# Cross-attention and mixture-of-experts layer: wq, wk and bq loaded from ScalarE's queue, another order at the start, and q evicted by one ScalarE and one VectorE instruction

## The chip, the cores and the metric

One core of a Trainium2 chip runs the whole program. The metric is the device time of one execution in microseconds (us). Five engines work side by side, each through its own list of instructions: TensorE (PE; PEld is its weight load), VectorE (DVE), ScalarE (ACT), GpSimd (POOL) and SyncE (SP), which here only issues transfers. They wait for one another by semaphores written into the program.

## What is computed

A layer of four batches with 256 tokens of 128 features: cross-attention to a context of 1601 rows a batch, then a mixture of four experts of which two are kept per token. The change concerns the first half.

```python
kp = einsum('bsd,ed->bse', ctx, Wk)
vp = einsum('bsd,ed->bse', ctx, Wv) + bv
qp = einsum('bsd,ed->bse', layernorm(x), Wq) + bq
scores = einsum('bqd,bkd->bqk', qp, kp) / sqrt(128)
probs = softmax(scores, axis=-1)
x = x + einsum('bqd,ed->bqe', einsum('bqk,bkd->bqd', probs, vp), Wo) + bo
# then: x = x + experts(layernorm(x)), gates from the two largest router logits
```

## The kernel before

Wq and Wk are multiplied into one matrix (qk_w, with the bias folded into q_bias), so that q is made straight from the normalised x (xn) and meets the raw context. All operands of the scores are split into a high and a low part (ctxT_hi and ctxT_lo, q_hi and q_lo), and a score is the sum of three matmuls: high by high (L952), high by low (L953), low by high (L955). The 1601 context rows of a batch are transposed on TensorE in four groups, three of 512 rows and one of 65 (fill_ctxT, matmuls at L925); ScalarE evicts each group to ctxT_hi (L408), and VectorE subtracts that from the PSUM bank to get ctxT_lo (L626). x's two tiles of a batch are transposed at L909 (fill_xn1T), evicted to xn1T by ScalarE, and multiplied by qk_w at L916 (fill_q). take_q evicts q twice on ScalarE, to q_f in full precision (L420) and to q_hi (L421), and VectorE's q_low subtracts the two (L645).

There are eight query tiles of 128 tokens, two per batch. For each, the scores are made in two halves (score(t, h)), VectorE takes the row maxima (L605, L609), ScalarE the exponentials (L445), TensorE transposes the probabilities (L934) and multiplies them with the context. The experts follow, 32 units of three times three matmuls.

Results that leave TensorE go through four PSUM banks (transit0, transit1, acc0, acc1). The list `slots` names every result in the order in which TensorE makes them, and `banks` gives each the bank whose last use is longest ago. READERS says who evicts a result, "A" for ScalarE, "D" for VectorE, "AD" for first the one and then the other; before TensorE fills a bank anew, it waits for the last reader of the result that was there. The counters act_took and dve_took count evictions in the order of that list, and filled counts the results made.

Nothing schedules the instructions: each engine runs them as its part of the program has them. SyncE issues the loads one after the other: x of batch 0 (L286), wq (L287), wk (L288), bq (L289), the context of batch 0 in three parts (L282 to L284), the rest of x, the context of batch 1, and so on. TensorE starts with eight warm-up matmuls on zeros (L1036), then waits for wq, wk and bq and makes the product (L1040) and the bias column (L1041); then come x's transposes, group 0, q, and groups 1 to 3. ScalarE and VectorE evict in that order too.

## Time and profile before

| | us |
|---|---|
| median of three runs | 160.76 |
| lowest and highest | 159.97, 161.58 |
| profiled execution, span (its time apart from the span is not given) | 159.9 |
| TensorE busy | 145.5 |
| VectorE busy | 110.9 |
| ScalarE busy | 85.6 |
| GpSimd busy | 76.9 |

The span runs from the first to the last instruction of one profiled execution. A busy share is an average over parts that have different limits. Idle time is put down to whoever released the engine last. In rows with a name such as `ctxT_hi<-acc` the part ahead of the arrow is what is written, the part behind it what is read.

### The profile page before, as it was taken

The page shows a single profiled execution, that of the slowest core. Times are in us where ns is not written, and L with a number is a line of the kernel's source. Part 1 is how long each engine was busy: PE and PEld are TensorE (multiplying, and loading weights), DVE is VectorE, ACT ScalarE, POOL GpSimd, SP SyncE. Part 2 cuts the span into 40 slices and gives each one's busy share as a digit, 9 for nine tenths or more (in the row PEclk, how much of TensorE's full clock was granted, in tenths as well). Part 3 has the DMA queues.
Part 4 walks back from the last instruction along what each step waited for, and adds up shares of the span by engine and source line. Part 5 has one row for each costly group of instructions (what it writes and reads, how often), then busy time and mean ns, then how long its engine had stood idle before and what let it go on. Part 6 is the DMA issues. An engine that isn't in the chain of part 4 may idle for free.

```text
span 159.9 us, 2388 instructions
## 1 busy us (share of the span) xinstructions
PE 145.5 (91%) x789; PEld 122.8 (77%) x789; DVE 110.9 (69%) x243; ACT 85.6 (54%) x175; POOL 76.9 (48%) x66
## 2 busy tenths in 40 slices
PE   7896989999599995999695999999999999999981
PEld 7775768989489984988595878887778888888871
DVE  2168879579998799789497773486683646345673
ACT  3266596959246572548622455635555645555540
POOL 2201077005771066707888365636866546567600
PEclk9999999999959999999999999999999999999999
DMA  3989700000422004310000007000004302000001
GB/s 77 334 245 369 256 4 0 0 2 6 131 61 70 0 0 131 76 59 0 0 4 0 0 4 262 4 0 0 2 0 125 141 0 69 0 0 0 0 0 66
DMA packets 7365, 10.00 MB, mean 63 GB/s; under 512 B 1173, under 2 KB 5050, under 8 KB 7098
## 3 DMA queue, kind: packets, MB, share of 16 engines
q1 hardware_dynamic: 7354, 9.86, 19.2%
q8 instruction: 6, 0.10, 0.3%
q14 instruction: 5, 0.04, 0.1%
HBM read 9.31 MB, written 0.54 MB: 62 GB/s over the span
## 4 chain that ended last, share of the span: by engine, by line
PE 66%; DVE 20%; ACT 5%; issue 3%; DMA 2%; SPq 1%; DVEq 0%
PE scores L900 9%; PE scores L902 9%; PE scores L901 9%; DVE w_hi L651 5%; PE acc L977 5%; PE acc L900 5%; PE acc L901 5%; PE acc L902 5%; DVE probsT_lo L634 3%; PE transit L934 3%; DVE row_max L605 3%; PE scores L952 3%; PE transit L925 3%; PE scores L955 3%; PE scores L953 3%
## 5 line engine op out<-in xcount | busy, mean ns | idle before, releaser
L385 POOL TENSOR_TENSOR probsT_lo<-probs,probsT_hi 128x512 fp32r<-128x512 f32 x19 | 24.5, 1292 | 18.4 <-ACT probsT_hi L535 18.4
L900 PE MATMUL scores<-xn2T_hi,w_hi 128*128 128x512 f32 x64 | 26.1, 408 | 0.0
L820 DVE TENSOR_TENSOR probs<-scores,probs 128x512 f32<-128x512 f32 x20 | 13.8, 691 | 17.4 <-PE scores L902 10.1
L902 PE MATMUL scores<-xn2T_hi,w_lo 128*128 128x512 f32 x64 | 25.3, 395 | 0.0
L901 PE MATMUL scores<-xn2T_lo,w_hi 128*128 128x512 f32 x64 | 25.3, 395 | 0.0
L535 ACT ACTIVATE probsT_hi<-probs 128x512 fp32r<-128x512 f32 x20 | 12.7, 633 | 19.3 <-DVE probs L820 19.3
L327 POOL TENSOR_TENSOR rstd<-var_eps,neg_half 128x2 f32<-128x2 f32 x8 | 6.1, 760 | 33.6 <-DVE var_eps L585 33.6
L332 POOL TENSOR_TENSOR w_lo<-w_raw,w_hi 128x512 fp32r<-128x512 f32 x12 | 16.0, 1356 | 11.4 <-DVE w_hi L651 11.4
L529 ACT ACTIVATE probs<-scores 128x512 f32<-128x512 f32 x31 | 18.2, 592 | 2.1 <-PE scores L902 2.1
L605 DVE TENSOR_REDUCE row_max<-scores 128x1 f32<-128x1024 f32 (+1 forms) x16 | 15.4, 984 | 1.9 <-PE scores L955 1.7
L445 ACT ACTIVATE probs<-scores,neg_max 128x1024 f32<-128x1024 f32 (+1 forms) x16 | 14.8, 932 | 2.6 <-DVE neg_max L609 2.5
L385 POOL TENSOR_TENSOR probsT_lo<-ctx_sb,probsT_hi 128x512 fp32r<-128x512 f32 x9 | 11.8, 1307 | 7.5 <-ACT probsT_hi L535 7.5
L952 PE MATMUL scores<-ctxT_hi,q_hi 128*128 128x512 f32 (+1 forms) x32 | 12.6, 395 | 2.1 <-ACT probs L445 1.4
L902 PEld LDWEIGHTS scores<-xn2T_hi,w_lo 128*128 128x128 f32 x64 | 12.0, 188 | 2.9
L900 PEld LDWEIGHTS scores<-xn2T_hi,w_hi 128*128 128x128 f32 x64 | 12.0, 188 | 2.7
L901 PEld LDWEIGHTS scores<-xn2T_lo,w_hi 128*128 128x128 f32 x64 | 12.1, 188 | 2.4
L820 DVE TENSOR_TENSOR ctx_sb<-scores,probs 128x512 f32<-128x512 f32 x11 | 7.6, 691 | 8.1 <-ACT probs L529 4.8
L934 PE MATMUL transit<-ident,probs 128*128 128x128 f32 (+1 forms) x77 | 11.0, 274 | 0.6 <-DVE probsT_lo L634 0.5
L535 ACT ACTIVATE probsT_hi<-ctx_sb 128x512 fp32r<-128x512 f32 x11 | 6.9, 630 | 8.4 <-DVE ctx_sb L820 8.4
L900 PE MATMUL acc<-probsT_hi,w_hi 128*128 128x512 f32 x28 | 11.2, 402 | 0.0
L977 PE MATMUL acc<-probsT,ctx_sb 128*128 128x256 f32 (+1 forms) x40 | 11.1, 412 | 0.0
L901 PE MATMUL acc<-probsT_lo,w_hi 128*128 128x512 f32 x28 | 11.1, 395 | 0.0
(166 smaller groups left out, 345.3 us busy)
## 6 DMA issues: line engine op xcount, KB each, us to landing
w_raw<-in_L_ffn_w_dram SPq DMA_DIRECT2D x12, 256.0 KB, 3.0
ctx_sb<-in_ctx_dram SPq DMA_DIRECT2D x4, 512.0 KB, 5.7
ctx_sb<-gates_scratch SPq DMA_DIRECT2D x2, 1024.0 KB, 4.7
ctx_sb<-in_ctx_dram SPq DMA_DIRECT2D x4, 256.0 KB
out_dram<-x_sb SPq DMA_DIRECT2D x4, 128.0 KB, 1.9
x_sb<-in_x_dram SPq DMA_DIRECT2D x1, 384.0 KB, 5.9
ctx_sb<-in_ctx_dram SPq DMA_DIRECT2D x4, 32.5 KB
x_sb<-in_x_dram SPq DMA_DIRECT2D x1, 128.0 KB, 2.1
```

The lines of the kernel that those rows point to most:

```text
L332: nc.gpsimd.tensor_tensor(w_lo[:, e, which, :], w_raw[:, k % RAW, :], w_hi[:, e, which, :].bitcast(F32), ALU.subtract).then_inc(wl_ready, 1)
L385: nc.gpsimd.tensor_tensor(h_lo[:, n % 3, :], h_f[n % 3], h_hi[:, n % 3, :].bitcast(F32), ALU.subtract).then_inc(hl_done, 1)
L529: nc.scalar.activation(act_a[:, n % 2, :], a_ps[n % 2], ACT.Silu).then_inc(silu_done, 1)
L535: nc.scalar.activation(h_hi[:, n % 3, :], h_f[n % 3], ACT.Copy).then_inc(hh_done, 1)
L605: nc.vector.tensor_reduce(row_max[:, t, h:h + 1], scores[:, lo:hi], AXX, ALU.max).then_inc(dve_step, 1)
L820: nc.vector.tensor_tensor(h_f[n % 3], b_ps[n % 2], act_a[:, n % 2, :], ALU.mult).then_inc(h_done, 1)
L900: nc.tensor.matmul(dst, lhs_hi, rhs_hi, start=first, stop=False)
L901: nc.tensor.matmul(dst, lhs_hi, rhs_lo, start=False, stop=False)
L902: return nc.tensor.matmul(dst, lhs_lo, rhs_hi, start=False, stop=last)
L934: ins = nc.tensor.transpose(bank(s)[0:r, i * P:(i + 1) * P], probs[:, t % 2, c * P:c * P + r], ident[:, :])
L952: nc.tensor.matmul(scores[:, c0:c1], hi, ctxT_hi[:, b % 2, c0:c1], start=True, stop=False)
L977: ins = nc.tensor.matmul(acc[0][:, 0:S], ctx_sb[0:r, b, c, :], probsT[0:r, b % 2, c - SPLIT_C, :], start=(n == 0), stop=(n == NCH - 1))
```

## The change

Five things change together.

- wq, wk and bq are no longer issued by SyncE between x and the context, but by ScalarE ahead of its table load.
- The first context group is transposed ahead of x, and the second ahead of q. The list of slots, TensorE, ScalarE and VectorE all take this order.
- q is evicted by one ScalarE instruction, to q_hi; q_low then makes q_lo on VectorE from the PSUM bank with a scalar_tensor_tensor (bank plus q_bias minus q_hi). q_f and the semaphore q_split are gone, q's reader is "AD", and the scores wait on dve_took.
- The scale of the scores is applied to qk_w when it is evicted, and no longer to q.
- The identity matrix has a semaphore of its own (ident_ready), and consts_ready counts to 4.

```diff
-        READERS = {"qk_w": "A", ..., "xn1T": "A", "q": "A", "ctxT": "AD",
+        READERS = {"qk_w": "A", ..., "xn1T": "A", "q": "AD", "ctxT": "AD",
...
-        slots = [("qk_w",), ("xn1T", 0), ("ctxT", 0, 0), ("q", 0)] + [("ctxT", 0, g) for g in range(1, NG)]
+        slots = [("qk_w",), ("ctxT", 0, 0), ("xn1T", 0), ("ctxT", 0, 1), ("q", 0), ("ctxT", 0, 2), ("ctxT", 0, 3)]
...
             sp.dma_start(xs[:, 0], xv[:, 0]).then_inc(x0_loaded, 16)
-            sp.dma_start(wq_sb[:, :], wq).then_inc(wqk_loaded, 16)
-            sp.dma_start(wk_sb[:, :], wk).then_inc(wqk_loaded, 16)
-            sp.dma_start(bq_sb[:, :], bq.rearrange("(p o) -> p o", o=1)).then_inc(wqk_loaded, 16)
             load_ctx(0)
...
             def take_q(b):
                 s = ("q", b)
                 take(s)
-                if b >= 1:
-                    act.wait_ge(q_split, b)
-                nc.scalar.activation(q_f[:, :], bank(s)[:, 0:S], ACT.Identity, bias=q_bias[:, 0:1], scale=SCALE)
-                nc.scalar.activation(q_hi[:, b % 2, :], bank(s)[:, 0:S], ACT.Identity, bias=q_bias[:, 0:1],
-                                     scale=SCALE).then_inc(act_took, 1)
+                nc.scalar.activation(q_hi[:, b % 2, :], bank(s)[:, 0:S], ACT.Identity,
+                                     bias=q_bias[:, 0:1]).then_inc(act_took, 1)
...
+            act.dma_start(wq_sb[:, :], wq).then_inc(wqk_loaded, 16)
+            act.dma_start(wk_sb[:, :], wk).then_inc(wqk_loaded, 16)
+            act.dma_start(bq_sb[:, :], bq.rearrange("(p o) -> p o", o=1)).then_inc(wqk_loaded, 16)
             nc.scalar.preload_act_table(ACT.Exp)
...
-            nc.scalar.activation(qk_w[:, :], qk[:, 0:D], ACT.Copy).then_inc(act_took, 1)
+            nc.scalar.activation(qk_w[:, :], qk[:, 0:D], ACT.Copy, scale=SCALE).then_inc(act_took, 1)
...
             def q_low(b):
-                dve.wait_ge(act_took, takes(("q", b), "A"))
-                nc.vector.tensor_tensor(q_lo[:, b % 2, :], q_f[:, :], q_hi[:, b % 2, :].bitcast(F32),
-                                        ALU.subtract).then_inc(q_split, 1)
+                s = ("q", b)
+                dve.wait_ge(act_took, takes(s, "A"))
+                nc.vector.scalar_tensor_tensor(q_lo[:, b % 2, :], bank(s)[:, 0:S], q_bias[:, 0:1],
+                                               q_hi[:, b % 2, :].bitcast(F32), ALU.add,
+                                               ALU.subtract).then_inc(dve_took, 1)
...
                 if j == 0:
-                    pe.wait_ge(q_split, b + 1)
+                    pe.wait_ge(dve_took, takes(("q", b), "D"))
...
-            pe.wait_ge(consts_ready, 1)
+            pe.wait_ge(ident_ready, 1)
+            fill_ctxT(0, 0)
             fill_xn1T(0)
-            fill_ctxT(0, 0)
+            fill_ctxT(0, 1)
             fill_q(0)
-            for g in range(1, NG):
-                fill_ctxT(0, g)
+            fill_ctxT(0, 2)
+            fill_ctxT(0, 3)
```

TensorE's list at the start, from the warm-up matmuls to the first score matmul, stands so before (L909 transposes x, L925 the context, L916 makes q):

```order
L1036 MATMUL acc<-probs 128x128 x8
L1040 MATMUL transit<-wk_sb,wq_sb 128x128
L1041 MATMUL transit<-bq_sb,wk_sb 128x1
L909 MATMUL transit<-ident,xn 128x128 x2
L925 MATMUL acc<-ident,ctx_sb 128x128 x4
L916 MATMUL acc<-xn1T,qk_w 128x256
L925 MATMUL transit<-ident,ctx_sb 128x128 x8
L925 MATMUL acc<-ident,ctx_sb 128x65
L952 MATMUL scores<-ctxT_hi,q_hi 128x512
```

And so in the change:

```order
L1036 MATMUL acc<-probs 128x128 x8
L1040 MATMUL transit<-wk_sb,wq_sb 128x128
L1041 MATMUL transit<-bq_sb,wk_sb 128x1
L925 MATMUL transit<-ident,ctx_sb 128x128 x4
L909 MATMUL acc<-ident,xn 128x128 x2
L925 MATMUL acc<-ident,ctx_sb 128x128 x4
L916 MATMUL transit<-xn1T,qk_w 128x256
L925 MATMUL transit<-ident,ctx_sb 128x128 x4
L925 MATMUL acc<-ident,ctx_sb 128x65
L952 MATMUL scores<-ctxT_hi,q_hi 128x512
```

Group 0 has moved ahead of x, and one of the two groups behind q has moved ahead of it.

ScalarE's list from its first instruction to the last eviction of batch 0's context stands so before (ctxT_hi is a context group, 128x512 or the short one of 65):

```order
L468 ACT_TABLE_LOAD
L471 ACTIVATE q_bias<-transit 128x1
L472 ACTIVATE qk_w<-transit 128x128
L408 ACTIVATE xn1T<-transit 128x256
L408 ACTIVATE ctxT_hi<-acc 128x512
L420 ACTIVATE q_f<-acc,q_bias 128x256
L421 ACTIVATE q_hi<-acc,q_bias 128x256
L408 ACTIVATE ctxT_hi<-transit 128x512 x2
L408 ACTIVATE ctxT_hi<-acc 128x65
```

And so in the change:

```order
L461 DMA wq_sb<-in_L_xattn_Wq_dram 128x128
L462 DMA wk_sb<-in_L_xattn_Wk_dram 128x128
L463 DMA bq_sb<-in_L_xattn_bq_dram 128x1
L464 ACT_TABLE_LOAD
L467 ACTIVATE q_bias<-transit 128x1
L468 ACTIVATE qk_w<-transit 128x128
L404 ACTIVATE ctxT_hi<-transit 128x512
L404 ACTIVATE xn1T<-acc 128x256
L404 ACTIVATE ctxT_hi<-acc 128x512
L414 ACTIVATE q_hi<-transit,q_bias 128x256
L404 ACTIVATE ctxT_hi<-transit 128x512
L404 ACTIVATE ctxT_hi<-acc 128x65
```

Three loads stand ahead of the table load, two context groups ahead of q, and q is evicted once.

SyncE's first issues before:

```order
L286 DMA x_sb<-in_x_dram 128x256
L287 DMA wq_sb<-in_L_xattn_Wq_dram 128x128
L288 DMA wk_sb<-in_L_xattn_Wk_dram 128x128
L289 DMA bq_sb<-in_L_xattn_bq_dram 128x1
L282 DMA ctx_sb<-in_ctx_dram 128x1024
L283 DMA ctx_sb<-in_ctx_dram 128x512
```

And in the change:

```order
L285 DMA x_sb<-in_x_dram 128x256
L281 DMA ctx_sb<-in_ctx_dram 128x1024
L282 DMA ctx_sb<-in_ctx_dram 128x512
L283 DMA ctx_sb<-in_ctx_dram 65x128
L287 DMA x_sb<-in_x_dram 128x3x256
```

The context of batch 0 has moved up by three places, and all later loads with it.

## Rows read from the trace of the kernel before

**Rows 1.** Page, part 1 (busy us, share, instructions) and part 4 (chain by engine).
```profile
PE 145.5 (91%) x789; PEld 122.8 (77%) x789; DVE 110.9 (69%) x243; ACT 85.6 (54%) x175; POOL 76.9 (48%) x66
...
PE 66%; DVE 20%; ACT 5%; issue 3%; DMA 2%; SPq 1%; DVEq 0%
```

**Rows 2.** Chain of waits in order of time: start us, us, what.
```profile
2.58 3.88 DMA ctx_sb<-in_ctx_dram
6.51 1.12 PE acc L925 x4
...
8.48 1.71 PE transit L925 x8
...
11.98 1.90 DVE row_max L605 x2
...
37.03 0.33 DVE q_lo L645
```

**Rows 3.** Timeline of SyncE's queue: start us, us, engine, line, operation, tiles.
```profile
1.18 0.42 SPq L287 DMA_DIRECT2D wq_sb<-in_L_xattn_Wq_dram  x1
...
2.58 0.43 SPq L282 DMA_DIRECT2D ctx_sb<-in_ctx_dram  x1
```

**Rows 4.** Timeline of TensorE's matmuls, 0 to 10.5 us (idle time and its releaser in brackets).
```profile
1.05 3.78 PE L1036 MATMUL acc<-probs 128*128 128x128 f32 x16 [1.05 <-DVE probs L716]
...
5.05 0.42 PE L1041 MATMUL transit<-bq_sb,wk_sb 128*128 128x1 f32 x2
...
6.51 1.12 PE L925 MATMUL acc<-ident,ctx_sb 128*128 128x128 f32 x4 [0.42 <-DMA ctx_sb<-in_ctx_dram]
```

**Rows 5.** Windows: from:to, length, busy of PE, PEld, DVE, ACT, POOL; clock, DMA, GB/s.
```profile
4.41:6.51 2.10, 1.69 (x8) 1.27 (x7) 0.60 (x2) 0.72 (x3) 0.70 (x4) 1.00 0.91 338
6.51:9.98 3.47, 3.47 (x14) 3.18 (x15) 1.11 (x2) 2.04 (x5) 0.00 (x0) 1.00 0.97 347
```

**Rows 6.** Timeline of TensorE's weight loads, 9.9 to 11.8 us.
```profile
10.75 0.19 PEld L952 LDWEIGHTS scores<-ctxT_hi,q_hi 128*128 128x128 f32 x1 [0.37 <-DVE ctxT_lo L626]
```

**Rows 7.** Line L925, 6.5:10.2, then 27:29: ns min/median/max, first and last start.
```profile
L925 PE MATMUL transit<-ident,ctx_sb x8: 421/421/421, 8.3 to 9.8; 128*128 128x128 f32 x8
...
L925 PE MATMUL transit<-ident,ctx_sb x4: 272/273/331, 27.1 to 27.5; 128*128 128x128 f32 x4
```

**Rows 8.** Timeline of ScalarE and VectorE, first 6 us.
```profile
0.73 1.28 ACT L468 ACT_TABLE_LOAD   x1 [0.73 <-PEq L1224]
...
4.69 0.60 DVE L590 TENSOR_SCALAR xn<-x_sb,mean_var,rstd 128x128 f32<-128x128 f32 x2 [0.83 <-POOL rstd L327]
```

**Rows 9.** Timeline of all engines, around the second q.
```profile
18.75 0.47 ACT L420 ACTIVATE q_f<-acc,q_bias 128x256 f32<-128x256 f32 x1 [1.08 <-PE acc L916]
...
19.03 0.15 DVE L609 TENSOR_REDUCE neg_max<-row_max 128x1 f32<-128x2 f32 x1
...
19.12 0.47 ACT L421 ACTIVATE q_hi<-acc,q_bias 128x256 fp32r<-128x256 f32 x1
...
19.63 1.12 ACT L445 ACTIVATE probs<-scores,neg_max 128x1024 f32<-128x1024 f32 x1
...
19.64 0.66 PE L934 MATMUL acc<-ident,probs 128*128 128x128 f32 x4 [0.21 <-ACT q_hi L421]
```

**Rows 10.** Timeline of ScalarE, behind the third q.
```profile
36.07 0.60 ACT L408 ACTIVATE ctxT_hi<-transit 128x512 fp32r<-128x512 f32 x1 [0.88 <-PE transit L925]
```

**Rows 11.** Lines L645, L662 and L626: ns min/median/max, first and last start.
```profile
L645 DVE TENSOR_TENSOR q_lo<-q_f,q_hi x4: 417/421/424, 9.4 to 55.6; 128x256 fp32r<-128x256 f32 x4
...
L662 DVE SCALAR_TENSOR_TENSOR x<-transit,rdenom,x_bias x6: 340/346/351, 65.9 to 91.6; 128x128 f32<-128x128 f32 x6
...
L626 DVE TENSOR_TENSOR ctxT_lo<-transit,ctxT_hi x11: 225/681/692, 10.0 to 56.9; 128x512 fp32r<-128x512 f32 x9, 128x65 fp32r<-128x65 f32 x2
```

**Rows 12.** DMA issues: tiles, queue, count, KB each, median us from issue to landing.
```profile
bq_sb<-in_L_xattn_bq_dram SPq DMA_DIRECT2D x1, 0.5 KB, 2.2
...
rb_sb<-in_L_ffn_router_b_dram SPq DMA_DIRECT2D x1, 2.0 KB, 4.5
```

## What the change should do, and why

> **What bounds the kernel now.** I read the page first. TensorE is busy 91% of the span, VectorE 69%, ScalarE 54%, and of the chain that ended last two thirds lie on TensorE and a fifth on VectorE [rows 1]. The expert part at the end is TensorE's, and the change touches nothing there; only the moment at which that part starts can move. So I looked at the first 21 us and at the places of the second, third and fourth q.
>
> The chain of waits shows how the start hangs together [rows 2]: it lies 3.88 us on the first load of the context (issued at 2.58, landed at 6.46), then stays on TensorE (four transposes, q, eight transposes, scores) and goes to VectorE's row maxima at 11.98, ahead of the first exponential. SyncE's own timeline [rows 3] gives the spacing of the issues: the context's first load has its turn at 2.58, and the issue that stands right behind x's, wq's, is at 1.18.
>
> TensorE's timeline [rows 4] is the more important view. The warm-up matmuls fill it from 1.05 to 4.83, the product of wq and wk follows and bq's column until 5.47, then x's two transposes; it waits only 0.42 us for the context and then works without a pause, as the windows confirm: 1.69 us busy of 2.10, then 3.47 of 3.47 [rows 5]. So the late context is worth 0.42 us to TensorE, not 3.88: the rest of that wait lies beside work which TensorE must do anyhow. The second wait of the start stands among the weight loads [rows 6]: the second score piece waits 0.37 us at 10.75 for the low part of context group 1, which ScalarE and VectorE make only after q's.
>
> TensorE also runs slowly here. A transpose takes 421 ns (median) between 6.5 and 10.2 us and 272 ns later [rows 7], and eight of them take 1.71 us [rows 2], 0.85 for a group of four. The granted clock reads 1.00 in these windows [rows 5], so I go by the durations: this is the lower of the two clocks (1.2 GHz), and it rises at about 10 us, after unbroken work since 6.51.
>
> **The change part by part.**
>
> *Loads of wq, wk, bq on ScalarE's queue.* SyncE is rid of three issues, so the context's first load goes out at 1.18 instead of 2.58, 1.40 us earlier [rows 3]. With the same 3.88 us it lands at 5.06. TensorE is done with bq's column at 5.47 and needs the context then, since group 0 now stands ahead of x. That is 0.4 us of margin, so the idle 0.42 us goes: **-0.42**. What swallows the other 0.98 us of the earlier landing is TensorE's own row of work. x's transposes come behind group 0, at 5.47 + 0.85 = 6.3, and xn is ready at 4.69 + 0.60 = 5.29 [rows 8]: covered. ScalarE's three issues, at some 0.42 us each like SyncE's, cost it about 1.3 us ahead of its table load, which now takes 1.28 us from 0.73 [rows 8] and would end at about 3.4; its first eviction waits for bq's column at 5.47, so I cost this at nothing, with 2.1 us of cover. bq would be issued at about 1.65 and, with its 2.2 us [rows 12], land at 3.9. That gains nothing either, since the warm-up matmuls last until 4.83. The later loads of SyncE's queue all move up by 1.4 us, and no wait of the first 21 us ends on one of them.
>
> On this the Trainium skill ("DMA: Bandwidth & Descriptors", section "Issuing engines are not separate DMA queues") says that loads started from several engines end on the same 16 DMA engines and interleave, so that a second issuer saves issue time alone. By it 1.40 us is the most that the context can gain, and it speaks for the contention in the rivals below.
>
> *Order.* With group 1 of the context ahead of q on TensorE, ScalarE and VectorE, its low part is long done when the scores ask for it, and the 0.37 us wait goes: **-0.37**. Late next is q's own low part. After q's matmul TensorE has four transposes (0.85) and a short one (0.2) to do, 1.06 us at the low clock. In that time ScalarE makes q_hi (0.47) and VectorE q_lo (0.42 to 0.48), with some 0.1 us of hand-over: about equal, so 0.1 us remains at worst. Both terms put the first row maximum at 11.98 - 0.79 = 11.2.
>
> *One ScalarE eviction less.* q_f and q_hi start 0.37 us apart [rows 9]. For the second q this is on the path: q_f starts when TensorE is done, q_hi, vo_w and the second tile's exponential (19.63) follow on ScalarE without a gap, and score(2,0) needs that exponential. Its other input, the negated maximum, is ready at 19.18, so it can start at 19.26: **-0.37**. In exchange the bank of this q is given back by VectorE, not ScalarE: q_lo would end at about 19.7, where the transposes that take the bank now start at 19.64 and last 0.66. They end at 20.4, where the earlier exponential ends too (19.26 + 1.12), so score(2,0) is held by neither alone: no cost, but also no cover. For the third q ScalarE has 0.88 us of idle time right behind it [rows 10], and the fourth stands in the same surroundings: nothing gained. The third q's bank goes to transposes of the fourth tile's probabilities. Its exponential follows on ScalarE behind the eviction at 36.07 and takes 1.1 us, so it ends after q_lo's end at 37.36 [rows 2], and nothing is lost.
>
> *VectorE's q_lo from PSUM.* The trace has no scalar_tensor_tensor of 128x256. The nearest rows [rows 11]: q_lo now takes 421 ns from SBUF, x2's scalar_tensor_tensor of 128x128 from PSUM 346 ns, and ctxT_lo from PSUM grows from 225 ns at 65 columns to 681 at 512, 1.02 ns a column. So 346 + 128 x 1.02 = 477 ns. The bounds are 421 and 477; I take the upper, as it comes from the same operation. On the path it counts once, at the third q, where the chain holds q_lo at 37.03 [rows 2]: **+0.06**. Scaling qk_w instead of q is an operand of an instruction that is there anyway.
>
> Sum: -0.42 - 0.37 - 0.37 + 0.06 = **-1.10 us**. Against the profiled span of 159.9 that is 158.8. The page gives no time of that execution beside its span; the lowest of the three runs is 159.97 and the median 160.76, so the profiled one was a quick one. Off the median: 160.76 - 1.10 = 159.66, said as 159.7.
>
> **Bounds.** If the clock still rises at about 10 us, the scores that start 0.42 us earlier run their first part at the lower one: +0.2. If the context lands at 5.9 instead of 5.06, the 0.42 is gone; if the exponential is held by something else, 0.37 is gone. The other way, an earlier rise of the clock gives up to 0.5 more (next part). Together that is 0 to -1.6 us, 159.2 to 160.8, and the runs shown lie 0.8 us to both sides of their median.
>
> **The rivals.**
>
> *The clock rises earlier.* TensorE's work is broken once at the start, by the 0.42 us ahead of 6.51, and the clock rises after work without a break. In the change there would be no break from 1.05 on. If the clock is up by 6.7, group 1's transposes take half of 0.85, and the path becomes the evictions: group 0's (0.60) from 6.35, x's (0.38) until 7.35, q's matmul until 7.95, q_hi until 8.45, q_lo until 9.0, scores from 9.05. These last 1.6 us without the wait, so the first row maximum is at 10.65 instead of 11.2, 0.5 us sooner. Time: 159.2. Against it: nothing shows that a pause of 0.42 us kept the clock down. The Trainium skill ("TensorE: Matmul & The Clock Gate", Part 1) states that the slow clock is the default, that activity releases it and that the moment varies from run to run; the durations [rows 7] agree with the first half, and no row here shows the second.
>
> *The three weight loads come late.* TensorE's program puts their product ahead of group 0. In the profile bq takes 2.2 us on DMA queues that are nearly empty, and the router bias, also small, 4.5 us behind full ones [rows 12]. If bq, now issued beside the context's 800 KB, takes 4.5 us from 1.65, it lands at 6.15 and TensorE's product starts some 1.8 us late. The start then loses 1.8 - 0.42 - 0.37 = 1.0 us and q's eviction gives back 0.31: 0.7 us slower, 161.5. It decides from a landing at about 5.5 on, where the whole gain is used up. For it: both queues have bytes in flight at once. Against it: wq and wk go out before the context's bytes, and bq is half a kilobyte.
>
> *The context lands no sooner.* The DMA share is already 0.91 in 4.41:6.51 [rows 5]. If the landing stays at 6.46, group 0 at the head of TensorE's order makes x wait too, and TensorE stands still for 1.04 us instead of 0.42. That loses 0.62, the wait for group 1's low part still goes (-0.37), and with q's 0.31 the time is 160.7.
>
> **Chances.** Forecast as added up 0.55; earlier clock 0.22; context no sooner 0.13; weights late 0.10. About 1% (1.6 us) is what a measurement of this kernel can tell from no change. Faster by over 1% needs 159.15 or less: the lower half of the clock case and the low edge of the forecast, together 0.32. Slower by over 1% needs bq later still than in that case: 0.05. The rest, 0.63, is within 1%. The range is 158.5 to 161.1: from the clock case less 0.7 for the scatter of the runs, to half-way between no sooner context and late weights.
>
> **What would show it.** In the new profile: the context's first load issued near 1.2; TensorE without idle time between 1.05 and the scores; no wait for ctxT_lo at the second score piece; the first row maximum near 11.2; the second tile's exponential about 1.15 us earlier than 19.63, with one eviction of q ahead of vo_w; q_lo at 421 to 477 ns. I would be wrong if TensorE stands idle at 4.8 for bq, if it stands idle before group 0, if transposes at 7 us take 272 ns, or if score(2,0) starts later than 1 us ahead of where it is now.

## The result, and the profile after

The change makes the kernel slower. In the first comparison its median is 164.24 us (163.40 to 166.10, four executions) against 161.17 for the kernel before (159.97 to 161.73); the ratio is 1.0179 with a 95% interval of 1.0132 to 1.0226, so the change is slower, but whether by more than 2% is not settled. A ratio, here and below, counts only executions within 1.5% of the fastest one of their kernel. The prediction was 159.7 us, within 158.5 to 161.1.

The profiled execution took 164.26 us with a span of 162.5, so 1.8 us lie outside the span. The page, parts 1 and 4, answers to [rows 1]:

```profile
PE 146.2 (90%) x789; PEld 123.0 (76%) x789; DVE 110.8 (68%) x243; ACT 84.3 (52%) x171; POOL 76.9 (47%) x66
...
PE 62%; DVE 24%; ACT 5%; issue 3%; DMA 3%; ACTq 1%; DVEq 0%
```

Nearly the same work is done (TensorE 146.2 us busy instead of 145.5) in a span that is 2.6 us longer: most of the time went into waiting, and the chain has a new member on ScalarE's queue. The chain of waits shows it, start and duration in us, as in [rows 2]:

```profile
1.65 5.30 DMA bq_sb<-in_L_xattn_bq_dram
...
7.00 0.80 PE transit L1040 x2
...
11.25 0.48 ACT q_hi L414
...
11.76 0.49 DVE q_lo L643
...
12.30 0.62 PE scores L952
...
14.12 1.90 DVE row_max L602 x2
```

It no longer lies on the context but on bq: half a kilobyte, issued by ScalarE at 1.65, lands 5.30 us later, at 6.95. The DMA issues of the changed kernel (tiles, queue, count, KB, us from issue to landing; answers to [rows 12]) show that bq is not alone; before, wq, wk and bq took 1.9, 2.0 and 2.2 us:

```profile
wq_sb<-in_L_xattn_Wq_dram ACTq DMA_DIRECT2D x1, 64.0 KB, 2.6
wk_sb<-in_L_xattn_Wk_dram ACTq DMA_DIRECT2D x1, 64.0 KB, 4.3
...
bq_sb<-in_L_xattn_bq_dram ACTq DMA_DIRECT2D x1, 0.5 KB, 5.3
```

TensorE's matmuls and weight loads (idle time and its releaser in brackets) answer to [rows 4] and [rows 6]:

```profile
7.00 0.80 PE L1040 MATMUL transit<-wk_sb,wq_sb 128*128 128x128 f32 x2 [2.16 <-DMA bq_sb<-in_L_xattn_bq_dram]
7.59 0.43 PE L1041 MATMUL transit<-bq_sb,wk_sb 128*128 128x1 f32 x2
...
12.30 0.29 PEld L952 LDWEIGHTS scores<-ctxT_hi,q_hi 128*128 128x128 f32 x1 [0.42 <-DVE q_lo L643]
```

Two things stand there. TensorE is idle for 2.16 us behind its warm-up matmuls, until bq is there, with the product first in its list and everything else behind it. And the scores now wait 0.42 us, for q_lo. The wait for ctxT_lo and the idle 0.42 us ahead of group 0 are gone, as forecast. The sum closes: bq's column (L1041) starts at 7.59 instead of 5.05, +2.54; less 0.42 and 0.37, plus 0.42, gives +2.17, and the first row maximum stands at 14.12 instead of 11.98, +2.14.

At the second q all engines' timeline answers to [rows 9]:

```profile
20.88 0.47 ACT L414 ACTIVATE q_hi<-acc,q_bias 128x256 fp32r<-128x256 f32 x1 [1.08 <-PE acc L916]
...
21.25 0.27 ACT L404 ACTIVATE vo_w<-transit 128x128 f32<-128x128 f32 x1
...
21.41 1.12 ACT L438 ACTIVATE probs<-scores,neg_max 128x1024 f32<-128x1024 f32 x1
...
21.93 0.66 PE L934 MATMUL acc<-ident,probs 128*128 128x128 f32 x4 [0.37 <-DVE q_lo L643]
```

From q's eviction to the exponential it is 0.53 us where it was 0.88, so one ScalarE eviction less gives 0.35 us back. From here on the changed kernel is 1.78 us behind (21.41 against 19.63), and it stays so until the middle of the program. VectorE's ctx_hi of a later batch, first before and then in the change, is 1.76 us apart:

```profile
41.57 0.68 DVE L641 CAST ctx_hi<-ctx_sb 128x1024 fp32r<-128x1024 f32 x1
...
43.33 0.68 DVE L638 CAST ctx_hi<-ctx_sb 128x1024 fp32r<-128x1024 f32 x1
```

The last 0.8 us of the pair have another source. Windows (from:to, length, busy of PE, PEld, DVE, ACT, POOL; granted clock, DMA share, GB/s) of the kernel before and then of the change:

```profile
44.00:48.00 4.00, 4.00 (x17) 3.40 (x16) 3.97 (x7) 1.93 (x3) 3.14 (x3) 0.57 0.23 62
...
64.00:68.00 4.00, 4.00 (x31) 3.79 (x30) 3.00 (x12) 2.21 (x5) 2.90 (x4) 1.00 0.30 76
```

```profile
44.00:48.00 4.00, 3.33 (x21) 3.00 (x22) 3.97 (x8) 1.53 (x4) 3.90 (x3) 1.00 0.26 66
...
64.00:68.00 4.00, 4.00 (x16) 3.38 (x15) 2.20 (x5) 1.93 (x4) 3.40 (x3) 0.60 0.16 44
```

Each of the two executions has one such window in which the granted clock falls, to 0.57 and 0.60, but at another place: at 44 us before, at 64 us after, where TensorE has 16 matmuls in four microseconds instead of 31. Transposes of the probabilities (L934) show what that does to the distance. In the kernel before:

```profile
62.24 0.32 PE L934 MATMUL transit<-ident,probs 128*65 128x128 f32 x1 [0.54 <-DVE probsT_lo L634]
...
67.08 1.04 PE L934 MATMUL transit<-ident,probs 128*128 128x128 f32 x8
```

And in the change:

```profile
63.16 0.33 PE L934 MATMUL transit<-ident,probs 128*65 128x128 f32 x1 [0.54 <-DVE probsT_lo L631]
...
69.65 1.03 PE L934 MATMUL transit<-ident,probs 128*128 128x128 f32 x8
```

The distance goes from 1.76 down to 0.92 (the stretch of the kernel before costs 0.84) and then up to 2.57 (that of the change costs 1.65). Net 0.8 us of this pair's 2.6 belong to where the low clock fell in these two executions; 1.76 us are the change's in this pair. The place is not the change's doing: in a second profile of the same program (change_again, below) the granted clock is 0.50 from 43 to 46 us.

### The profile page after: what moved, and what is told of

Its sections match the earlier page's. It is cut to its first block, busy times and chain, and to the rows that moved or that the text cites. A ratio compares the mean times of both kernels' runs of the same rounds, so it can differ in the third digit from the quotient of the medians.

```text
span 162.5 us, 2382 instructions
## 1 busy us (share of the span) xinstructions
PE 146.2 (90%) x789; PEld 123.0 (76%) x789; DVE 110.8 (68%) x243; ACT 84.3 (52%) x171; POOL 76.9 (47%) x66
## 4 chain that ended last, share of the span: by engine, by line
PE 62%; DVE 24%; ACT 5%; issue 3%; DMA 3%; ACTq 1%; DVEq 0%
PE scores L900 9%; PE scores L901 9%; PE scores L902 9%; DVE w_hi L650 5%; PE acc L900 5%; PE acc L901 4%; PE acc L902 4%; DVE row_max L602 4%; PE acc L977 3%; DVE probsT_lo L631 3%; DMA bq_sb<-in_L_xattn_bq_dram 3%; PE scores L952 3%; PE scores L955 2%; PE transit L934 2%; PE scores L953 2%
## 5 line engine op out<-in xcount | busy, mean ns | idle before, releaser
L934 PE MATMUL transit<-ident,probs 128*128 128x128 f32 (+1 forms) x77 | 11.3, 276 | 0.6 <-DVE probsT_lo L631 0.5
```

## The experiments

Each stands beside runs of the kernel before on the same chip, whose median was 160.8 to 161.0. "Base" says which of the two kernels was edited. Times are medians of two to twelve executions. Each landing is read from one profiled execution.

**Is it the loads?** loads_on_act_only, base the kernel before: the loads move, nothing else.

```diff
-            sp.dma_start(wq_sb[:, :], wq).then_inc(wqk_loaded, 16)
-            sp.dma_start(wk_sb[:, :], wk).then_inc(wqk_loaded, 16)
-            sp.dma_start(bq_sb[:, :], bq.rearrange("(p o) -> p o", o=1)).then_inc(wqk_loaded, 16)
...
+            act.dma_start(wq_sb[:, :], wq).then_inc(wqk_loaded, 16)
+            act.dma_start(wk_sb[:, :], wk).then_inc(wqk_loaded, 16)
+            act.dma_start(bq_sb[:, :], bq.rearrange("(p o) -> p o", o=1)).then_inc(wqk_loaded, 16)
             nc.scalar.preload_act_table(ACT.Exp)
```

> The kernel before with one edit: wq, wk and bq are issued by ScalarE ahead of its table load; order and eviction of q as before. Theory (the packets of the two queues share the DMA engines, so the three loads wait among the context's): bq lands at about 7.0 as in the change (6.95), TensorE's product starts there instead of at 4.41, the first row maximum moves from 11.98 to about 14.1 and the time is 2.0 to 2.5 us above before. Rival (order or eviction costs the time): the first row maximum stays within 0.5 us of 11.98 and the time within 0.5 us of before.

Measured: 164.25 us against 160.95, ratio 1.0188 (1.0096 to 1.0280). TensorE's timeline:

```profile
8.89 0.79 PE L1040 MATMUL transit<-wk_sb,wq_sb 128*128 128x128 f32 x2 [4.06 <-DMA bq_sb<-in_L_xattn_bq_dram]
```

The loads alone reproduce the loss. bq took 7.2 us from 1.66, to 8.85, more than in the change and than the 7.0 expected; this profile is of the slowest of the four executions (165.31 us), and its first row maximum stands at 15.64.

loads_back_on_sp, base the change: the diff above the other way round; the three loads stand on SyncE between x and the context again.

```diff
+            sp.dma_start(wq_sb[:, :], wq).then_inc(wqk_loaded, 16)
...
             load_ctx(0)
...
-            act.dma_start(wq_sb[:, :], wq).then_inc(wqk_loaded, 16)
...
```

> The change with one edit undone: wq, wk and bq are issued by SyncE between x and the context again. Theory: bq lands at about 4.3, the product starts at about 4.4; the context lands at about 6.5, TensorE waits 1.0 us for it ahead of group 0, the first row maximum comes at 12.2 (11.98 + 0.62 - 0.37), the second tile's exponential 0.1 us later than before (19.63), and the time is within 0.5 us of before. Rival (order or eviction costs the time): about 2 to 3 us slower than before, as the change.

Measured: 161.30, ratio 1.0018 (0.9975 to 1.0062). The loss is gone, but the other four edits bring nothing that can be measured. TensorE waits for the context instead:

```profile
6.74 0.63 PE L925 MATMUL transit<-ident,ctx_sb 128*128 128x128 f32 x4 [1.31 <-DMA ctx_sb<-in_ctx_dram]
```

With group 0 ahead of x, what was an idle 0.42 us is 1.31, since x's transposes can no longer fill it. The first row maximum, at 12.88, and the second tile's exponential, at 20.16, came later than expected; in this profile the granted clock reads 0.50 from 9 to 12 us.

**Is ScalarE's queue slow, or do its loads wait among SyncE's?** context_waits_for_weights, base the change: SyncE holds the context until wq, wk and bq have landed.

```diff
             sp.dma_start(xs[:, 0], xv[:, 0]).then_inc(x0_loaded, 16)
+            sp.wait_ge(wqk_loaded, 48)
             load_ctx(0)
```

> The change with one more wait: SyncE issues nothing behind x of batch 0 until wq, wk and bq have landed. Theory (sharing): without the context's packets beside them the three loads take 2.0 to 2.3 us each as before, bq lands at about 4.0 instead of 6.95, and the context, issued then, lands at 6.5 to 7.9; first row maximum between 12.2 and 13.6. Rival (ScalarE's queue itself is slow, by its issue, its table load or its ring): bq still lands at 6 to 7, the context at 9 to 11, first row maximum at 15 or later.

Measured: 164.19 (two executions), ratio 1.0217 (1.0098 to 1.0335). The context now lands at 7.91, TensorE is idle for 2.56 us ahead of group 0, and the first row maximum, at 14.82, missed the 12.2 to 13.6 expected. The chain of waits:

```profile
1.65 2.27 DMA bq_sb<-in_L_xattn_bq_dram
...
3.94 3.97 DMA ctx_sb<-in_ctx_dram
```

The queue itself is as quick as SyncE's: 2.27 us for bq, 2.2 before [rows 12].

change_first_context_alone, base the change: SyncE issues the first context load and then waits until it has landed, before it issues anything more.

```diff
                 sp.dma_start(ctx_sb[:, b, 0:8, :], keys[:, 0:8, :]).then_inc(ctx_loaded[b][0], 16)
+                if b == 0:
+                    sp.wait_ge(ctx_loaded[0][0], 16)
                 sp.dma_start(ctx_sb[:, b, 8:FULL, :], keys[:, 8:FULL, :]).then_inc(ctx_loaded[b][1], 16)
```

> The change with one more wait: SyncE issues nothing behind the context's first load until that load has landed; wq, wk and bq stay on ScalarE's queue. Theory (bq's pieces wait among all of SyncE's packets, not only the first load's): bq has only 512 KB beside it and lands at 4.5 to 5.5 instead of 6.5 to 9, the context at 4.5 to 5.5, the first row maximum at 11.5 to 12.5 with the low clock, and the time is within 1 us of before. Rival (the first load alone is enough to hold up the second queue): bq at 6 or later, time 1.5 us or more above before.

Measured: 160.56 against 160.81, ratio 0.9991 (0.9960 to 1.0023). One wait takes the whole loss away. The chain of waits, then SyncE's own timeline, where its second context load goes out when the first has landed, and the second tile's exponential, which stands where it stood before (19.63):

```profile
1.65 3.73 DMA bq_sb<-in_L_xattn_bq_dram
```

```profile
1.18 0.42 SPq L281 DMA_DIRECT2D ctx_sb<-in_ctx_dram  x1
5.07 0.33 SPq L284 DMA_DIRECT2D ctx_sb<-in_ctx_dram  x1
```

```profile
19.70 1.12 ACT L440 ACTIVATE probs<-scores,neg_max 128x1024 f32<-128x1024 f32 x1
```

bq lands at 5.38 instead of 6.95. Beside one context load it takes 3.73 us, beside none 2.27, beside all of SyncE's 5.30: it waits among SyncE's transfers, though ScalarE's queue issued it.

**What makes bq the last of the three?** bq_first_on_act, base the change: bq is issued ahead of wq and wk.

```diff
+            act.dma_start(bq_sb[:, :], bq.rearrange("(p o) -> p o", o=1)).then_inc(wqk_loaded, 16)
             act.dma_start(wq_sb[:, :], wq).then_inc(wqk_loaded, 16)
             act.dma_start(wk_sb[:, :], wk).then_inc(wqk_loaded, 16)
-            act.dma_start(bq_sb[:, :], bq.rearrange("(p o) -> p o", o=1)).then_inc(wqk_loaded, 16)
```

> The change with the order on ScalarE's queue turned: bq, wq, wk instead of wq, wk, bq. If the place in the queue counts (each packet of this queue waits for one of the context's), bq lands early at about 3.0, but wk, now third, lands at 6 to 7 and the product starts no earlier than 6: the time stays within 0.7 us of the change. If it is the 128 small pieces of bq that are slow, wk lands at about 5.5 as in the change (1.17 + 4.3 = 5.5), the product starts at 5.5 and the time is 1.5 us below the change.

Measured: 163.32 (two executions), ratio 1.0163 (1.0050 to 1.0275). The DMA issues:

```profile
wq_sb<-in_L_xattn_Wq_dram ACTq DMA_DIRECT2D x1, 64.0 KB, 4.2
wk_sb<-in_L_xattn_Wk_dram ACTq DMA_DIRECT2D x1, 64.0 KB, 4.6
...
bq_sb<-in_L_xattn_bq_dram ACTq DMA_DIRECT2D x1, 0.5 KB, 2.6
```

Again the load that stands third is the late one: wk now, at 1.65 + 4.61 = 6.26. So it is not bq's kind of load alone.

change_bq_one_piece, base the change, with q's bias left out of the computation: bq goes as one row of 512 bytes, in place of 128 pieces of 4 bytes, to a tile that is not read.

```diff
-            act.dma_start(bq_sb[:, :], bq.rearrange("(p o) -> p o", o=1)).then_inc(wqk_loaded, 16)
+            act.dma_start(bq_row[:, :], bq.rearrange("(o p) -> o p", o=1)).then_inc(wqk_loaded, 16)
```

> The change with the same edit (bq as one row of 512 bytes, q's bias left out). If place in the second queue counts, the row still comes up behind wq and wk, which landed at 5.5: the last of the three lands at 5.4 to 5.8, the product starts there, the first row maximum comes at 12.4 to 12.9 with the low clock. If it was bq's pieces that held up the whole second queue, wk lands at 3.5 to 4.5 and the product starts before 5. If neither, the last still lands at 6.5 or later.

Measured: 160.31 against 160.82, ratio 0.9983 (0.9948 to 1.0019). The chain of waits:

```profile
1.65 3.72 DMA bq_row<-in_L_xattn_bq_dram
```

In the same place, behind wq and wk, the row lands at 5.37; the 128 pieces land at 6.54, 6.95 and 8.85 in the three profiles with all of SyncE's loads beside them (change_again's, the change's and loads_on_act_only's). Both count: the row in third place beside SyncE's loads lands at about 5.4, where even the pieces land at 3.92 with SyncE held, and going in pieces adds 1.2 to 3.5 us, by one profile each.

**What are the other edits worth?** eviction_only, base the kernel before: one ScalarE eviction, q_lo from PSUM, the scale on qk_w, as in the change.

```diff
-                nc.scalar.activation(q_f[:, :], bank(s)[:, 0:S], ACT.Identity, bias=q_bias[:, 0:1], scale=SCALE)
...
-                nc.vector.tensor_tensor(q_lo[:, b % 2, :], q_f[:, :], q_hi[:, b % 2, :].bitcast(F32),
...
+                nc.vector.scalar_tensor_tensor(q_lo[:, b % 2, :], bank(s)[:, 0:S], q_bias[:, 0:1],
...
```

> The kernel before with the new eviction of q alone (one ScalarE instruction, q_lo from PSUM, scale on qk_w); loads and order as before. Theory: the second tile's exponential starts 0.37 us sooner after the end of the second q's matmul than before, the first q gains 0.37 too since q_hi and group 1 are evicted sooner, so the first row maximum comes at about 11.6 instead of 11.98 and the time falls by 0.3 to 0.8 us. Rival (the bank given back by VectorE, or the longer q_lo, costs what the eviction saves): time within 0.2 us of before or above it.

Measured: 160.83 against 160.86, ratio 0.9983 (0.9951 to 1.0015). ScalarE's timeline has the forecast step:

```profile
17.49 0.47 ACT L418 ACTIVATE q_hi<-acc,q_bias 128x256 fp32r<-128x256 f32 x1 [1.08 <-PE acc L915]
17.86 0.27 ACT L408 ACTIVATE vo_w<-transit 128x128 f32<-128x128 f32 x1
18.02 1.12 ACT L442 ACTIVATE probs<-scores,neg_max 128x1024 f32<-128x1024 f32 x1
```

0.53 us again. The gain of 0.35 us is seen in the trace, and is too small for the times; the 0.3 to 0.8 us expected are not confirmed. The first row maximum, at 10.74 instead of 11.6, says nothing of the eviction, as TensorE has the higher clock here from 6.44 on.

x_first_group1_ahead_of_q, base the change: the loads back on SyncE, x's transposes ahead of group 0, group 1 still ahead of q.

```diff
-        slots = [("qk_w",), ("ctxT", 0, 0), ("xn1T", 0), ("ctxT", 0, 1), ("q", 0), ("ctxT", 0, 2), ("ctxT", 0, 3)]
+        slots = [("qk_w",), ("xn1T", 0), ("ctxT", 0, 0), ("ctxT", 0, 1), ("q", 0), ("ctxT", 0, 2), ("ctxT", 0, 3)]
```

> The change with the loads back on SyncE and x's transposes ahead of group 0 again; group 1 stays ahead of q, the eviction is the new one. Theory: x's transposes lie under the wait for the context again (0.42 us of idle time instead of 1.31 in the run with the loads back and group 0 first), and nothing waits for group 1's low part, so the first row maximum comes at 11.4 to 11.9 and the time is 0.4 to 1.1 us below before. Rival (group 1 ahead of q makes q_lo the last input of the scores and costs as much): first row maximum at 11.98 or later, time within 0.3 us of before.

Measured: 160.70, ratio 0.9981 (0.9947 to 1.0014). TensorE's weight loads:

```profile
9.79 0.19 PEld L952 LDWEIGHTS scores<-ctxT_hi,q_hi 128*128 128x128 f32 x1 [0.85 <-DVE q_lo L643]
```

The scores no longer wait for ctxT_lo, but 0.85 us for q_lo: the order trades one for the other, and not evenly. This profile and eviction_only's have the higher clock from the context's landing on, and differ in the order and in a semaphore of the identity matrix alone; from the first context transpose to the first row maximum it is 4.76 us here (6.73 to 11.49) and 4.30 there (6.44 to 10.74). At the higher clock the new order costs 0.46 us.

**Can the context be had sooner without the loss?** split_wk_on_sp, base the change: wk goes back to SyncE between x and the context; wq and bq stay on ScalarE's queue.

```diff
             sp.dma_start(xs[:, 0], xv[:, 0]).then_inc(x0_loaded, 16)
+            sp.dma_start(wk_sb[:, :], wk).then_inc(wqk_loaded, 16)
             load_ctx(0)
...
-            act.dma_start(wk_sb[:, :], wk).then_inc(wqk_loaded, 16)
```

> The change with wk on SyncE's queue between x and the context; ScalarE issues wq and bq only. Theory (a load waits only for bytes that are in flight when its own packets come up): bq is issued at about 1.2, the context at 1.65, so bq's packets run ahead of most of the context's; bq lands at 3.5 to 4.5, the product starts at about 4.4 to 4.7, the context lands at 5.5 to 6.0, the first row maximum comes at 11.2 to 11.9 and the time is 0.5 to 1.0 us below before. Rival (anything on the second queue waits as long as the context's first load): bq at 6 or later, product at 6 or later, time 1 us or more above before.

Measured: 161.98 against 160.86, ratio 1.0026 (0.9985 to 1.0068). bq takes 2.4 us and the product is on time. But the chain of waits has

```profile
1.64 4.78 DMA ctx_sb<-in_ctx_dram
```

Issued 0.94 us sooner than before, the context lands at 6.42 instead of 6.46, not at the 5.5 to 6.0 expected. Four runs looked for the reason. split_first_context_alone (on split_wk_on_sp, the wait of change_first_context_alone):

> The run split_wk_on_sp with one more wait: SyncE issues nothing behind the context's first load until that load has landed. Open is why the first load, issued 0.94 us sooner than before in that run, landed at 6.42, no sooner than before (6.46). Theory (the loads issued behind it are worked on by the same DMA engines at the same time and delay its last packets): it lands at 4.0 to 5.0, TensorE has it when bq's column is done (5.5), its idle time ahead of group 0 is below 0.2 us instead of 1.08, and with the low clock at the start the first row maximum comes at 11.3 to 11.8. Rival (what is ahead of it, bq's 128 small pieces above all, sets its landing): it lands at 6.0 or later all the same.

split_batch_context_alone (the same, with the wait behind all three parts of batch 0's context):

```diff
             load_ctx(0)
+            sp.wait_ge(ctx_loaded[0][0], 16)
             sp.dma_start(xs[:, 1:B], xv[:, 1:B]).then_inc(x_loaded, 16)
```

> As the run split_first_context_alone, but the wait stands behind all three loads of batch 0's context, so 288 KB more are in flight beside the first load. Theory (loads behind it delay it): it lands 0.5 to 1.0 us later than in that run, between 4.5 and 6.0. Rival (what is ahead of it sets its landing): no difference between the two, 6.0 or later in both.

before_first_context_alone (the same wait as in the first, base the kernel before):

> The kernel before with that wait as its only edit. Theory (loads behind the first one delay it): the first load lands at 5.4 to 5.9 instead of 6.46, TensorE's idle 0.42 us shrinks to nothing, and the time falls by 0.2 to 0.5 us; if the later loads come too late, TensorE waits for the context's second load at about 8.5 and the gain is lost. Rival (what is ahead sets the landing): landing at 6.2 to 6.6, time as before or above it.

before_bq_one_piece (base the kernel before; bq as one row, q's bias left out):

```diff
-            sp.dma_start(bq_sb[:, :], bq.rearrange("(p o) -> p o", o=1)).then_inc(wqk_loaded, 16)
+            sp.dma_start(bq_row[:, :], bq.rearrange("(o p) -> o p", o=1)).then_inc(wqk_loaded, 16)
```

> The kernel before, but bq is loaded as one row of 512 bytes into another tile instead of 128 pieces of 4 bytes, and q's bias is left out (bq_sb is set to zero); all issues keep their places. Theory (bq's 128 pieces take up the DMA engines for some 0.7 us ahead of the context): the first context load lands at 5.4 to 5.9 instead of 6.4 to 6.75, the DMA rate of 3:4 is 200 GB/s or more instead of 78 to 103, TensorE's idle time ahead of group 0 falls from 0.4 to at most 0.1 us. Rival (the pieces cost nothing, the first load needs 3.9 us behind anything): landing at 6.3 to 6.7, 78 to 100 GB/s in 3:4 as before.

Measured: 163.47, 161.79, 162.62 and 160.65 against 160.81 (the last 160.82), ratios 1.0157 (1.0105 to 1.0209), 1.0044 (1.0011 to 1.0077), 1.0136 (1.0098 to 1.0175) and 0.9995 (0.9966 to 1.0023). The first context load in their chains, in this order:

```profile
1.64 4.62 DMA ctx_sb<-in_ctx_dram
```

```profile
1.64 4.58 DMA ctx_sb<-in_ctx_dram
```

```profile
2.58 4.17 DMA ctx_sb<-in_ctx_dram
```

```profile
2.47 4.11 DMA ctx_sb<-in_ctx_dram
```

With nothing issued behind it, or only the rest of batch 0's context, the load takes about as long as with everything behind it (4.62 and 4.58 against 4.78; 4.17 against 3.88), and in the kernel before bq as one row does not shorten it (4.11). Neither theory is borne out by these profiles. The waits cost time: in before_first_context_alone TensorE stands idle for another 0.64 us, at 13.82, for a later part of the context. What sets the 3.8 to 4.9 us that the first load takes over all profiles stays open.

split_bq_one_piece, base the change, full computation: wk on SyncE; bq as one row, turned into a column by a matmul of one row; seven warm-up rounds in place of eight.

```diff
-    WARM = 8
+    WARM = 7
...
+            act.dma_start(bq_row[:, :], bq.rearrange("(o p) -> o p", o=1)).then_inc(bq_loaded, 16)
...
+            nc.scalar.activation(bq_sb[:, :], scores[:, 0:1], ACT.Copy).then_inc(bq_ready, 1)
...
+            nc.tensor.matmul(scores[:, 0:1], bq_row[:, :], ident[0:1, 0:1], start=True, stop=True).then_inc(bq_turned, 1)
```

> A version that computes the whole reference: the run split_wk_on_sp (x, wk, then the context on SyncE; wq, bq on ScalarE) with bq loaded as one row, turned into a column by a one-row matmul against the identity, evicted by ScalarE to bq_sb ahead of the bias column; one warm-up matmul less. Theory (bq's pieces delayed the context by 0.7 us in that run): the context lands at 5.2 to 5.8 instead of 6.42, TensorE waits at most 0.4 us ahead of group 0 instead of 1.08, the first row maximum comes at 11.4 to 12.1 with the low clock, and the time is 0.3 to 1.0 us below before. Rival (landing as late as in that run): row maximum at 12.7 and time 0.4 us or more above before.

Measured: 161.11 against 160.82, ratio 1.0018 (0.9983 to 1.0053). The context lands at 5.87, 0.55 us sooner than in split_wk_on_sp (one profile each), TensorE hardly waits for loads, and the scores wait 0.77 us for q_lo; the 0.3 to 1.0 us expected did not come. No version is measurably quicker than the kernel before.

**How much of it varies by itself?** change_again: the change once more, with more executions.

> The change itself once more, for the size and for the place where the clock is low in the middle. Theory: bq lands at 6.5 to 8, the product starts there, and the time is 2 to 3.5 us above before. Of that, 1.8 us are there at the second tile's exponential whatever the clock does; if the stretch at the lower clock stands at another place again, the rest differs by up to 1 us from the first profile's 0.8.

Measured: a median of 163.67 over twelve executions (160.81 to 165.16) against 160.86. The ratio, 1.0059 (1.0000 to 1.0119), rests on the four quickest of the twelve and says little; the medians stand as 1.0175. Its profile came from one of the quicker executions, 161.44 us. bq landed at 1.66 + 4.88 = 6.54. TensorE's transposes (line L925 from 6.5 to 12 us: ns min/median/max, first and last start), first in the profile above and then in this one:

```profile
L925 PE MATMUL transit<-ident,ctx_sb x8: 421/422/454, 7.9 to 11.6; 128*128 128x128 f32 x8
```

```profile
L925 PE MATMUL transit<-ident,ctx_sb x8: 272/273/308, 7.0 to 9.6; 128*128 128x128 f32 x8
```

The same program on the lower clock (1.2 GHz) until past 11 us, and on the higher one (2.4 GHz) from 7 us on. Its first row maximum stands at 12.20 instead of 14.12; 0.41 us of that are bq's landing, the rest goes with the clock. The expectation that the second tile's exponential would be 1.8 us late "whatever the clock does" fell: it stands at 19.48, ahead of the 19.63 of the kernel before:

```profile
19.48 1.12 ACT L438 ACTIVATE probs<-scores,neg_max 128x1024 f32<-128x1024 f32 x1
```

The nearest profile of the kernel before with the higher clock at the start is before_bq_one_piece's, where this exponential starts at 18.78. At that clock, and with bq at 6.54, the change is 0.70 us behind.

## Why the prediction was wrong

**The step that failed** is "bq would be issued at about 1.65 and, with its 2.2 us [rows 12], land at 3.9. That gains nothing either". The issue was right to the hundredth; the landing was at 6.95. The 2.2 us came from a row in which little else moved. What bq meets in each kernel is seen in the windows from 3 to 4 us, first before, then after:

```profile
3.00:4.00 1.00, 1.00 (x7) 1.00 (x7) 0.79 (x5) 0.00 (x0) 0.06 (x1) 1.00 0.53 78
```

```profile
3.00:4.00 1.00, 1.00 (x7) 1.00 (x7) 0.79 (x5) 0.42 (x1) 0.00 (x0) 1.00 0.91 309
```

78 GB/s were moved before, 309 in the change. Moving the loads off SyncE's queue brought the context's bytes forward into the time in which wq, wk and bq travel. The term put at nothing measured +2.54 us at L1041, and all the other terms together could not make that good: 2.54 - 0.42 - 0.37 + 0.42 - 0.35 = 1.82, against the 1.78 read at the second tile's exponential.

**The rival had the mechanism.** "The three weight loads come late" named the place, the row that spoke for it (4.5 us for the router bias behind full queues) and the point from which it decides, a landing at about 5.5. The runs bracket that point: those whose profiles have the last of the three at 5.37 and 5.38 gave ratios of 0.9983 and 0.9991, those with 6.26 and 8.85 gave 1.0163 and 1.0188. It got a chance of 0.10, since "wq and wk go out before the context's bytes"; only wq does (0.73), while wk goes out at 1.17 together with the context, and took 4.3 us. With its 4.5 us replaced by the measured 5.3 its own sum is 162.3 us, and with q_lo's wait 162.7: that is the 1.8 us of the pair of profiles, and still short of the median of 164.24. The Trainium skill ("DMA: Bandwidth & Descriptors", section "Issuing engines are not separate DMA queues") says that loads from several engines end on the same DMA engines and interleave; the runs agree (bq 2.27 us with SyncE held, 5.30 with it running). The prediction took that sentence as a bound on the gain and counted it in favour of the rival, but put no price on the loads moved.

**"With the same 3.88 us it lands at 5.06"** missed in the profile of the change. Its DMA issues of the first 3 us have the load at 4.9 us, so it landed at 6.07:

```profile
ctx_sb<-in_ctx_dram SPq DMA_DIRECT2D x1, 512.0 KB, 4.9
```

That profile stands alone: issued at 1.17 or 1.18, the load took 4.2 us in change_again, 4.0 in bq_first_on_act and change_bq_one_piece, and 3.9 in loads_on_act_only and change_first_context_alone, so the step was about right in most. TensorE didn't notice, as bq came later still, and the 0.42 us ahead of group 0 did go.

**The order gave nothing.** The wait for ctxT_lo went, -0.37. "0.1 us remains at worst" for q_lo was too small: 0.42 in the change, and 0.77 to 0.85 where the transposes behind q run at the higher clock, since then the work that should cover the evictions is over sooner.

**The earlier clock** was given 0.22, and one execution of the change had it: in change_again transposes take 272 ns from 7 us on. The first row maximum still came at 12.20 and not at 10.65, as TensorE had stood idle for 1.75 us until bq was there.

**What held.** The context's issue at 1.17; the table load, now at 2.14, hidden; no wait for ctxT_lo; q's eviction, 0.35 for 0.37; q_lo from PSUM, 478 to 484 ns for 477, by VectorE's line:

```profile
L643 DVE SCALAR_TENSOR_TENSOR q_lo<-acc,q_bias,q_hi x3: 478/478/483, 21.4 to 56.5; 128x256 fp32r<-128x256 f32 x3
```

The bank that VectorE now gives back late makes L934 wait 0.37 us at 21.93; it ends at 22.59, beside the exponential's 22.53, so it costs next to nothing, as was worked out.

**The base.** "The profiled one was a quick one" was wrong too: executions of the kernel before with a span of 160.0 took 161.8, so the profiled one lay above the median. The forecast came off the median, so this moved nothing.

**What stays open.** The pair of profiles explains 1.76 us by the change and 0.8 by the stretch at the low clock; the medians differ by 2.8 to 3.1. Single executions of the change took 160.81 to 166.10 us, so the quickest lose nothing that can be seen. Three profiles with the loads on ScalarE's queue beside all of SyncE's go the same way: bq at 6.54 with the higher clock in an execution of 161.44 us, 6.95 with the lower in one of 164.26, 8.85 with the lower in one of 165.31 (loads_on_act_only). How often executions without a profile have bq later, or the clock lower, isn't seen. Nor is it shown why bq's landing differs by 2.3 us between them.

## What to carry to other kernels

A load that moves to another engine's queue doesn't run ahead of what the first queue sends: price it by a row in which the same kind of load travelled beside full queues, and not by its row in the old place. Issue what gates the first work ahead of the bulk loads, above all if it comes in many small pieces; to hold the bulk loads back until it has landed cost as much here as it saved (164.19), while holding them back behind the first of them alone took the loss away (160.56). When an order is changed to remove one wait, work out which input is then the last one, at both clocks.

## What the runs showed of the hardware that was not expected

- The load of half a kilobyte, bq, took 2.1 to 7.2 us, by what travelled beside it, its place in the queue and its pieces.
- The first context load took 3.8 to 4.9 us, and with nothing issued behind it 3.89, 4.17 and 4.62. In split_wk_on_sp an issue 0.94 us sooner gave a landing 0.04 us sooner.
- At the start the clock differs between executions of one program: transposes of 422 and 273 ns at the same place. The Trainium skill ("TensorE: Matmul & The Clock Gate", Part 1) states that the moment of release varies from run to run, and these two profiles agree with it. The granted clock reads 1.00 from 8 to 12 us in both, so the durations have to be read.
- The stretch at the low granted clock lies at 44 us in the profile of the kernel before, at 64 in the change's, at 43 in change_again's and at 9 in loads_back_on_sp's, and it moved the distance of the first two by 0.8 us.
